# Scores and transposed scores of the attention stage, issued as one stretch

**Profile.** One profiled execution on the slowest core, in us unless ns is written; L12 is line 12 of the kernel. 1 busy time (PEld: TensorE's weight loads), 2 busy tenths in 40 slices (PEclk: granted clock), 3 DMA queues, 4 the chain that ended last, 5 costly groups with the idle time before them and its releaser, 6 DMA issues. The chain is left out here.

```text
span 1219.6 us, 26695 instructions
## 1 busy us (share of the span) xinstructions
PE 1018.6 (84%) x8478; PEld 826.8 (68%) x8479; DVE 677.2 (56%) x1754; ACT 536.0 (44%) x1008; POOL 249.2 (20%) x285
## 2 busy tenths in 40 slices
PE   4975388999999999999998615999999999999991
PEld 3754266766667766666666414888888888888881
DVE  3544356666767767775775332555555554554550
ACT  2443256766666666665665202233232232332330
POOL 0000200022222211112221130233233233233232
PEclk8998579999999999997998656999999999999996
DMA  5764200011111111111111132232232232232225
GB/s 109 242 217 156 64 1 10 27 45 44 43 42 36 43 37 39 40 38 28 43 43 35 36 109 90 37 54 49 39 53 49 40 53 47 42 53 45 44 36 152
DMA packets 77367, 73.47 MB, mean 60 GB/s; under 512 B 24989, under 2 KB 72919, under 8 KB 77143
## 3 DMA queue, kind: packets, MB, share of 16 engines
q1 hardware_dynamic: 48502, 52.90, 15.0%
q0 software_dynamic: 19424, 19.01, 9.2%
q10 hardware_dynamic: 9408, 1.15, 0.7%
HBM read 43.08 MB, written 33.98 MB: 63 GB/s over the span
## 5 line engine op out<-in xcount | busy, mean ns | idle before, releaser
L1412 ACT ACTIVATE hg<-ps,b1s 128x256 f32<-128x256 f32 x312 | 122.4, 475 | 297.3 <-PE ps L1552 297.1
L1552 PE MATMUL ps<-xs,w1s 128*128 128x256 bf16 x1872 | 215.4, 276 | 21.5 <-issue 15.8
L1552 PEld LDWEIGHTS ps<-xs,w1s 128*128 x1872 | 183.6, 99 | 50.3 <-issue 27.3
L1567 PE MATMUL ps<-w2s,hs 128*128 x1872 | 210.6, 273 | 0.0
L1567 PEld LDWEIGHTS ps<-w2s,hs 128*128 128x128 bf16 x1872 | 183.2, 98 | 20.7
L1514 POOL DMA_INDIRECT acc<-yt,target x78 | 126.4, 1620 | 48.6 <-issue 48.6
L775 POOL DMA_INDIRECT rows<-pay,slot x64 | 77.7, 1215 | 249.3 <-DVE slot L935 219.9
L622 ACT ACTIVATE p<-ps 125x752 f32<-125x752 f32 x128 | 101.9, 796 | 58.9 <-PE ps L1097 57.8
L1455 DVE CAST hs<-hg 128x1024 bf16<-128x1024 f32 x78 | 56.3, 722 | 109.1 <-ACT hg L1412 109.1
L638 ACT ACTIVATE qs<-ps 2x500 fp32r<-2x500 f32 x128 | 74.2, 579 | 52.6 <-PE ps L1129 51.3
L1457 DVE TENSOR_TENSOR hs<-hg,hs 128x1024 bf16<-128x1024 f32 x78 | 95.6, 1225 | 2.7
(11 more groups left out here) (203 smaller groups left out, 1589.8 us busy)
## 6 DMA issues: line engine op xcount, KB each, us to landing
wraw<-in_L_ffn_w SPq DMA_DIRECT2D x16, 1024.0 KB, 7.2
tile_in<-rows SPq DMA_DIRECT2D x39, 272.0 KB, 3.1
h_ln<-acc SPq DMA_DIRECT2D x17, 250.0 KB
acc<-hout SPq DMA_DIRECT2D x16, 250.0 KB
h_new<-acc SPq DMA_DIRECT2D x16, 250.0 KB
acc<-h_new SPq DMA_DIRECT2D x16, 250.0 KB
out<-acc SPq DMA_DIRECT2D x1, 4000.0 KB, 14.6
rows<-p SPq DMA_DIRECT2D x5, 272.0 KB, 6.8
```

Of the source, the lines that this page charges most:

```text
L1412: ins = act.activation(hg[u][:, j, :], hidden(j), ACT.Gelu, bias=b1s[:, bass.ds(e, 1), j])
L1552: mm = pe.matmul(hidden(j), w, xs[u][:, c, xp, :], start=n == 0, stop=n == 3 * DC - 1)
L1567: mm = pe.matmul(ps[:, BY + u, t * D:(t + 1) * D], hs[u][:, j, hp, t * 128:(t + 1) * 128], w, start=j == 0 and hp == 0 and wp == 0, stop=j ...
```

**Timings so far.**

| what | value |
|---|---|
| median of three | 1223.76 us (1214.11 to 1232.41) |
| profiled execution, its own time | 1221.37 us |
| its span | 1219.6 us |
| PE busy | 1018.6 us, 84% |
| PE weight loads busy | 826.8 us, 68% |
| DVE busy | 677.2 us, 56% |
| ACT busy | 536.0 us, 44% |
| granted TensorE clock, mean | 0.918 of full |

**Task.**

```python
def _L0_attn_ref(x, W_dq, W_uq, W_dkv, W_uk, W_uv, W_o):
    c_q = x @ W_dq
    Q = (c_q @ W_uq).reshape(Bx, Sx, N_HEADS, D_K)
    c_kv = x @ W_dkv
    K = (c_kv @ W_uk).reshape(Bx, Sx, N_HEADS, D_K)
    V = (c_kv @ W_uv).reshape(Bx, Sx, N_HEADS, D_K)
    scores = jnp.einsum('bqhd,bkhd->bhqk', Q, K) / math.sqrt(D_K)
    causal = jnp.tril(jnp.ones((Sx, Sx), dtype=bool))
    scores = jnp.where(causal, scores, -jnp.inf)
    attn = jax.nn.softmax(scores, axis=-1)
    out = jnp.einsum('bhqk,bkhd->bqhd', attn, V).reshape(Bx, Sx, N_HEADS * D_K)
    return out @ W_o

h = _L0_tok_ref(x, ...)
h = h + _L0_attn_ref(_layernorm(h, axis=-1), ...)
h = h + _L0_ffn_ref(_layernorm(h, axis=-1), ...)
```

**Change tried.** The function that issued two masks and four products is split in two. In each step, where scores of step n+2 were followed, at once (half 0) or some groups later (half 1), by the transposed scores of step n, the four masks of both are now issued first and the eight products behind them. In half 0 the products of the scores thereby come behind the waits of the transposed scores. In half 1 the transposed scores move ahead of the transposes (turn_o, turn, turn_max) and of compress.

```diff
--- before.py
+++ after.py
@@ -1085,12 +1085,15 @@
                                            start=False, stop=True)
                         mm.then_inc(done, 1)
 
-                def masked(bank, mask, lower, upper):
+                def masks(bank, mask):
 
                     for a in range(2):
                         both = ps[0:TT, bank + a, 0:2 * S].rearrange("p (k n) -> p k n", k=2)[:, :, 0:HALF]
                         pe.matmul(both, identb[0:TT, 0:TT], mask[:, :, :], start=True, stop=False,
                                   skip_group_check=True)
+
+                def products(bank, lower, upper):
+
                     for part in (lower, upper):
                         for a in range(2):
                             lhs, rhs, cols = part(slice(a * LOW, (a + 1) * LOW))
@@ -1100,17 +1103,17 @@
 
                 def scores(m, g, q):
 
-                    masked(BSC, mask_q,
-                           lambda rr: (qs[rr, g, q, 0:TT], ks[rr, g, q, 0:HALF], slice(0, HALF)),
-                           lambda rr: (qs[rr, g, q, TT:S], ks[rr, g, q, :], slice(HALF, BS))
-                           ).then_inc(s_ps, 1)
+                    products(BSC,
+                             lambda rr: (qs[rr, g, q, 0:TT], ks[rr, g, q, 0:HALF], slice(0, HALF)),
+                             lambda rr: (qs[rr, g, q, TT:S], ks[rr, g, q, :], slice(HALF, BS))
+                             ).then_inc(s_ps, 1)
 
                 def scores_t(n, g, q):
 
-                    masked(BST, mask_k,
-                           lambda rr: (ks[rr, g, q, 0:TT], qs[rr, g, q, :], slice(0, S)),
-                           lambda rr: (ks[rr, g, q, TT:S], qs[rr, g, q, S - HALF:S], slice(S, BS))
-                           ).then_inc(st_ps, 1)
+                    products(BST,
+                             lambda rr: (ks[rr, g, q, 0:TT], qs[rr, g, q, :], slice(0, S)),
+                             lambda rr: (ks[rr, g, q, TT:S], qs[rr, g, q, S - HALF:S], slice(S, BS))
+                             ).then_inc(st_ps, 1)
 
                 def values(n, g):
 
@@ -1198,12 +1201,14 @@
                     pe.wait_ge(k_split, m + 1)
                     if m:
                         pe.wait_ge(max_read, 2)
+                    masks(BSC, mask_q)
                     scores(m, m, 0)
                     if m:
 
                         pe.wait_ge(q_aug, 1)
                     project(m + 1, m + 1)
                     pe.wait_ge(max_read, 2 * m + 1)
+                    masks(BSC, mask_q)
                     scores(m, m, 1)
                     if m == 0:
                         pe.wait_ge(max_rows, 1)
@@ -1224,11 +1229,14 @@
                             pe.wait_ge(k_split, n + 3)
 
                             pe.wait_ge(max_read, 2 * n + 4)
-                            scores(n + 2, (d + 2) % NG, 0)
+                            masks(BSC, mask_q)
 
                         pe.wait_ge(q_aug, n + 1)
                         if back1 or d > 0:
                             pe.wait_ge(exp_done, 2 * n)
+                        masks(BST, mask_k)
+                        if ahead:
+                            scores(n + 2, (d + 2) % NG, 0)
                         scores_t(n, d, 0)
                         if proj:
                             pe.wait_ge(c_split, b + 1 if d == 0 else b + 2)
@@ -1262,7 +1270,12 @@
                             ranks()
                         if ahead:
                             pe.wait_ge(max_read, 2 * n + 5)
+                            masks(BSC, mask_q)
+                        pe.wait_ge(exp_done, 2 * n + 1)
+                        masks(BST, mask_k)
+                        if ahead:
                             scores(n + 2, (d + 2) % NG, 1)
+                        scores_t(n, d, 1)
                         if d == 1 and back1:
                             pe.wait_ge(o_read, NG * b)
                             if back2:
@@ -1281,8 +1294,6 @@
                         if d == 0 and not last:
                             pe.wait_ge(v_ready, b + 1)
                             compress(b + 1)
-                        pe.wait_ge(exp_done, 2 * n + 1)
-                        scores_t(n, d, 1)
                         if d == 2 and back1:
                             pe.wait_ge(on_turned, b)
                             out_proj()
```

**Forecast.** Attention was taken as bound by TensorE, nine tenths busy, and a ScalarE loop. Merging savings less emptied windows left 3 to 8 us lost; lower-clock stretches returned a few: about 2 us longer, 1226 us, range 1202 to 1243.

**After the run.** New time over old: 1.0166, so slower.

The changed kernel takes 1245.02 us (median of four, 1241.85 to 1249.24), the kernel before 1224.03 us in the same comparison. The ratio is 1.0166, with a 95% interval from 1.0120 to 1.0212. The forecast was 1226 us, with a range up to 1243 us. Each ratio in this document is taken over the executions in the faster of two states, so that it can differ from the quotient of the medians.

What follows compares the result with a forecast made beforehand.

Steps and rivals of the forecast that it cites:

- within 2%: Whole kernel: a measured time within 2% of the time before, chance 0.74; faster or slower by over 2%, 0.14 and 0.12.
- Merging saves about 0.35 us a stretch: Attention steps: eight products 0.58 us and four masks 0.52 us, against 1.46 us for two separate pairs; 43 us at most.
- The loop through ScalarE is about 2.8 us and does not shrink: Attention, from the start of the transposes to the mask: 2.83 us, which TensorE had filled with 0.38 us left idle.
- What the loop costs: Steps of a sequence: three grow as their windows are too empty, d=2 to d=3 shrinks; 0.6 us a sequence, 8 over 14.
- The wait for the normalised rows, 29.3 us over 14 times, hides part of it: Attention: this wait hides part of the growth of d=3 to d=0, so that some 3 to 8 us stay.
- Stretches at the lower clock are bound by TensorE alone and give a few microseconds back: Lower-clock stretches: with TensorE alone as the bound, they return a few microseconds, leaving a net of about 2 us longer.

**Why the prediction was wrong.**

The prediction gave 1226 us (1202 to 1243) with "within 2%" at 0.74; the kernel went from 1224.0 to 1245.0 us, a ratio of 1.0166 (1.0120 to 1.0212). It is slower, 2 us above the range, and the interval reaches past 2%.

**The main cause** is the position of the transposed scores of half 1, ahead of the transposes of the row maxima, together with the products of the scores that now stand behind the exponential in half 0. Both take work out of the window in which TensorE waits for ScalarE, and the two losses fall on the same wait. In step d=3 to 0 the wait for the exponential is 0.38 us in the kernel before, 0.80 us on average with half 0 changed alone, 0.64 us with half 1 changed alone, and 1.06 us with both: 0.42 and 0.26 us make 0.68 us. In the next two steps it is 1.24 and 1.00 us with both. Over the kernel the waits for the exponential rose from 11.8 to 55.1 us.

The times do not add up in this way. Half 0 changed alone took 1208.6 us (ratio 0.982 to the kernel before), half 1 alone 1228.5 us (1.006), both together 1245.0 us (1.017). Between 175 and 650 us the granted clock reads 0.98 with either half alone, but 0.91 with both (0.96 in the kernel before). Where the clock is nearly up, the four steps of a sequence take 31.84 us in the kernel before with its wait for the normalised rows filled by useless mask matmuls, 31.81 us with half 0 alone, 32.59 us with half 1 alone and 32.37 us in the changed kernel with its waits filled. So the direct price is that of half 1; half 0, with its merging, costs nothing by itself, and what the two lose only together is the clock.

**The price has two parts.** The first is direct: with the waits filled, so that the granted clock read 1.00 in both, the changed kernel took 1220.8 us and the kernel before 1206.0 us, 14.8 us apart (some 10 us by their ratios to the kernel before, 0.989 and 0.981, as they were not timed side by side). As the kernels ran, executions of the kernel before with a mean clock of 0.906 to 0.908 took 1230.5 to 1235.4 us (four of them), those of the changed kernel 1241.9 to 1245.4 us (three), some 11 us apart. By the steps of the filled kernels it is 0.53 us in each of 13 sequences and 5.0 us in the first eight steps (57.5 and 62.5 us), together 12 us. So the direct part is some 10 to 15 us. The second part is the clock, the remaining 6 to 11 of the 21 us between the medians. In the two profiled executions, which are 28 us apart, it is more: from 175 to 650 us the clock read 0.91 in the changed kernel and 0.96 before. With 1.2 and 2.4 GHz as the two levels, this is 475 x 2 x 0.09 = 86 us at half clock against 38 us. Two executions of the kernel before, at 1210.4 us with a mean clock of 0.932 and at 1245.5 us with 0.895, give the price of such time: about 97 us more at half clock, 35 us more in all, so 0.36 us for each; 48 us more are then some 17 us (an estimate from these rows), and 12 us direct and 17 us of clock make the 28 us within a microsecond.

Point by point:

- *Merging saves about 0.35 us a stretch.* Right in size. Moved but left unmerged, half 1 took 1240.4 us, merged 1228.5 us, and a step without a wait at the mask, d=2 to 3, went from 7.76 to 7.41 us. In half 0 alone the same step went from 7.30 to 6.97 us. A stretch with one change each way between the masks over 125 partitions and the 64-row products took 1.16 us, where two such stretches took 1.46 us. The Trainium skill, "TensorEngine Tiling (Array Packing)", section Key Properties, says that changing the tiling mode drains TensorE; the trace agrees in that fewer changes cost less.
- *The loop through ScalarE is about 2.8 us and does not shrink.* Right: 2.81 us in d=3 to 0 of the changed kernel against 2.83 us before.
- *What the loop costs: 0.35 us in d=3 to 0, 0.27 us in d=0 to 1, 0.35 us in d=1 to 2 and -0.38 us in d=2 to 3, or 0.6 us a sequence over 14 sequences, of which 3 to 8 us stay.* Mis-sized. The two filled kernels show +0.63, -0.53, +0.59 and -0.16 us, so that the sum of 0.53 us a sequence came out near the forecast by luck. The prediction had taken 0.52 us for four masks in a run, which leaves 0.21 us for the second pair. But the wait falls between the two pairs, and behind it they took 0.33 us to the next start; and in d=2 the output projection waited 0.24 us more for ScalarE's copy. The first two sequences were not in the sum. They lost 5.0 us with the waits filled and 10.3 us without. Their windows hold less work of earlier sequences or none; that this is why they lost more was not tested.
- *The wait for the normalised rows, 29.3 us over 14 times, hides part of it.* Right in kind, and d=0 to 1 became 10.58 - 9.20 = 1.38 us shorter. But 7.5 of the 29.3 us are the last of these waits, at the end of the attention, which hides nothing. The others fell from 21.8 to 5.9 us between 240 and 700 us.
- *Stretches at the lower clock are bound by TensorE alone and give a few microseconds back.* This is the step that failed. It took the clock as given. The longer waits made such stretches: matmuls of the projection ran at half clock in 20 of 60 steps, in 1 of 60 before, and this part came out as a loss of 6 to 11 us instead of a small gain. In the changed kernel a matmul of the projection took 0.41 us at 608.8 us, 1.3 us behind a wait of 1.03 us, and again at 626.5 us, behind one of 1.00 us; at 618.5 us, behind one of 1.24 us, it took 0.28 us, so that not every wait is followed by the lower clock. With the waits filled it was 1 of 60 steps, and the time was 24 us less. Not all of these 24 us came with the change: the kernel before gained some 22 us (1228.1 to 1206.0 us) when its own wait, for the normalised rows, was filled.

The Trainium skill, "TensorE: Matmul & The Clock Gate", section "Part 1: The HAM clock gate", tells of a gate that halves the array's clock according to how busy TensorE has been, and warns that the same kernel is caught differently from run to run. Both show here: the first in the 0.41 us against 0.28 us behind some waits and not behind others, the second in the 35 us between executions of the kernel before. Once its wait was filled, four executions lay within 2 us.

What stays open: at which length or density of waits the clock falls was not measured, nor why it stood higher with either half alone than in the kernel before. Moving the transposes of the maxima ahead of the merged stretch did not repair the change (1248.0 us, ratio 1.0136), because ScalarE also waits in its own order for the compression and for the turned output; an order that moves these as well was not tried.

**What to carry to other kernels.**

Before work is moved past a wait, ask which loop the wait closes and what is left inside the window, and count every loss that falls on the same wait: two moves that cost nothing or even gain alone can lose together. A wait on an otherwise busy TensorE is to be priced twice, for its own length and for the clock behind it, and filling it with idempotent matmuls is a quick test of the second price. It was also a gain here, some 22 us in the kernel before. And look at the steps at the start of a loop by themselves: their windows hold less work, and here the same change cost 10.3 us in the first eight steps of 64.

**What the hardware showed beyond expectation.**

- Waits of only 0.9 to 1.8 us, in a stage that otherwise kept TensorE at work, were followed by stretches at half clock. Ten short mask matmuls (1.24 us) in front of one such wait in each sequence took the clock between 175 and 650 us from 0.96 to 1.00 and the time from 1228.1 to 1206.0 us.
- The length of the last wait does not decide it alone. With half 0 changed alone the matmuls of the projection went to 0.41 us at 274.69 us, some 1.5 us behind a wait of 0.36 us, with no longer wait in the 5 us before; in the changed kernel they stayed at 0.28 us behind a wait of 1.24 us.
- The same program differed by 35 us (1210.4 to 1245.5 us) from execution to execution, in step with its mean granted clock (0.932 to 0.895).
- The second of the two small GpSimd operations ahead of the normalised rows (L766) came sooner after the first (L764) when the first was asked later. In the kernel before it came 1.89 us after it, in the changed one 0.49 us. The last indirect DMA (L775) had been issued 1.6 us ahead of the first operation in the kernel before (590.65 and 592.29 us) and 3.8 us in the changed one (612.79 and 616.57 us). That the DMAs held it up was not tested. Timeline of POOL in the kernel before:

```profile
594.90 0.20 POOL L766 TENSOR_TENSOR shift<-less_mean,rstd 125x2 f32<-125x2 f32 x1 [1.89 <-issue]
```

And in the changed kernel:

```profile
617.78 0.20 POOL L766 TENSOR_TENSOR shift<-less_mean,rstd 125x2 f32<-125x2 f32 x1 [0.49 <-issue]
```
